# Attention outputs normalized by channel after a DMA gather, in place of TensorE transposes, in a fused transformer layer

## The diff under test

Each head's 32 columns of the V tile now hold V and ones alternately. The product then has, for each channel, a row of output and right beside it a row of sums. After ScalarE has copied a group of four heads out of PSUM (into one of two halves of `oT`), a DMA reads its 128 rows and writes them as 64 partitions with two rows each, output and sum of a channel. VectorE inverts the sums and multiplies, for 128 channels at once; ScalarE and VectorE then make the high and low parts for the projection. The entries `otok0` to `otok3`, `ont0` and `ont1` with their 18 TensorE transposes per sample are gone. The order table, the bank assignment, the place of some DMAs in the queue and the order of GpSimd's image work are new.

```diff
 ORDER = {
...
+    0: [0, 1, "xt0", "pv3", 2],
+    1: [0, 1, "xt1", "y2", 2],
+    2: [0, "low_bv", 1, "qk0", "*divide1", 2, "*high_output1"],
+    3: [0, "*low_output1", "mt1", 1, "*split", "*wo", "*scales1", "qk1", 2],
+    4: [0, "proj0", "*high0", "*tern0", "*tern2", "proj1", 1, 2, "*norm2"],
+    5: [0, "*middle0", "low01", "mt2", "pv0", 1, 2],
+    6: [0, "qk2", "*normalize2", "qk3", 1, 2, "v01"],
+    7: [0, 1, "x2t0", 2, "*tern1", "*split", "*high1", "low23", "x2t1", "*edges"],
+    8: [0, 1, 2, "pv1", "ffn0"],
+    9: [0, 1, "w1t0", "*tern3", "mt3", 2, "*middle1", "ffn1"],
+    10: [0, "ffn2", 1, 2, "low45", "ffn3", "*square0", "low67"],
+    11: [0, "*scales2", 1, "v2", "*divide0", "ffn4", "*split", "*square2", "w1t1", "*proj0", "ffn5", "*round2", 2,
+        "*square4"],
+    12: [0, 1, "w1t2", "*proj1", "ffn6", 2, "ffn7", "*square6", "scale2", "*round6"],
+    13: [0, 1, 2, "w2t0", "mt0", "pv2", "w2t1", "*norm1"],
+    14: [0, 1, 2, "*high_output0", "*low_output0", "y0", "w1t3"],
+    15: [0, "*normalize1", "w2t2", 1, 2, "*split", "w2t3", "y1"],
...
-        oT = sb("oT", [P, SP3])
-        recip = sb("recip", [P, NT, 4])
-        o_norm = sb("o_norm", [P, NT, D])
+        oT = sb("oT", [P, 2, S])
+        o_sums = sb("o_sums", [P, 2, S])
...
+            def load_outputs(g, it, n):
+
+                step_taken(sp, f"pv{g}", it)
+                if not isinstance(n, int) or n or g > 1:
+                    wait_alone(sp, o_normT_ready, n * NC + g // 2)
+                sp.dma_start(o_sums[64 * (g % 2):64 * (g % 2) + 64, :, :], oT[:, g % 2, :]).then_inc(o_loaded, 16)
...
-            def take_pv(g, it):
+            def take_pv(g, it, n):
...
-                before = f"otok{(g - 1) % 4}"
-                if g == 3:
-                    take_wait(act, before, it, back=1)
-                elif has("prev", it) or g:
-                    take_wait(act, before, it)
+                if not isinstance(n, int) or n or g > 1:
+                    wait_alone(act, o_loaded, (n * GROUPS + g - 1) * 16)
                 k = BANK_OF[name]
-                act.activation(oT[:, 0:S], bank[k][:, 0:S], ACT.Copy).then_inc(drained[k], 1)
+                act.activation(oT[:, g % 2, :], bank[k][:, 0:S], ACT.Copy).then_inc(drained[k], 1)
+
+            def high_output(n, c, it):
+
+                wait_alone(act, o_divided, n * NC + c + 1)
+                if c == 0 and has("prev", it):
+                    step_taken(act, "proj1", it)
+                act.activation(o_normT[0][:, c, 0:S], o_sums[:, 0, :], ACT.Copy).then_inc(o_normT_high, 1)
...
-                dve.memset(v_next[:, :, :, HD:HD + 1], 1.0)
-                dve.memset(v_next[:, :, :, HD + 1:32], 0.0)
+                dve.memset(v_next[:, :, :, 1:32:2], 1.0)
...
-                    v_next[:, t:t + n, :, 0:HD],
+                    v_next[:, t:t + n, :, 0:32:2],
...
-            def head_outputs(b, g, it):
...
+            def divide(n, c):
+
+                wait_alone(dve, o_loaded, (n * GROUPS + 2 * c + 2) * 16)
+                dve.reciprocal(o_sums[:, 1, :], o_sums[:, 1, :]).then_inc(recip_ready, 1)
+                wait_alone(dve, recip_ready, n * NC + c + 1)
+                dve.tensor_tensor(o_sums[:, 0, :], o_sums[:, 0, :], o_sums[:, 1, :], ALU.mult).then_inc(o_divided, 1)
+
+            def low_output(n, c):
+
+                wait_alone(dve, o_normT_high, n * NC + c + 1)
+                dve.tensor_tensor(o_normT[1][:, c, 0:S], o_sums[:, 0, :], o_normT[0][:, c, 0:S].bitcast(F32),
+                                  ALU.subtract).then_inc(o_normT_ready, 1)
...
-            def head_outputs(g, it):
-
-                step_taken(pe, f"pv{g}", it)
-
-                def fn(ps):
-                    for t in range(NT):
-                        last = pe.transpose(ps[:, t * P:(t + 1) * P], oT[:, t * P:(t + 1) * P], ident[:, :])
-                    return last
-                fill(f"otok{g}", it, fn)
...
                 if kind == "proj":
                     if n == 0:
-                        step_taken(pe, "ont0", it, back=1)
-                        step_taken(pe, "ont1", it)
+                        wait_alone(pe, o_normT_ready, it * NC)
```

More of the change, by code:

```diff
@@ L51 @@
 ORDER = {
[17 rows of a table removed]
[17 rows of a table added]
 }
-PART_OF = dict(xt="next", mt="own", qk="next", v="next", pv="own", otok="own", ont="own", proj="prev", x2t="prev",
+PART_OF = dict(xt="next", mt="own", qk="next", v="next", pv="own", proj="prev", x2t="prev",
                ffn="prev", y="prev")
@@ L74 @@
 SQUARES = {"*square0": 0, "*square2": 2, "*square4": 4, "*square6": 6}
-PART_OF.update(pv3="prev", otok3="prev", ont1="prev", mt0="next", y2="late")
+PART_OF.update(pv3="prev", mt0="next", y2="late")
 BANK_OF = {name: k for k, names in enumerate((
-    "xt0 otok3 mt1 ont1 qk1 proj0 mt2 qk3 x2t0 ffn1 pv1 mt3 otok1 v2 ffn5 ffn7 pv2 otok2 y0 low_bv low01 low45 low67 w1t2 scale2 w1t3 w2t2".split(),
-    "pv3 y2 xt1 qk0 proj1 qk2 pv0 otok0 v01 x2t1 ffn0 ffn2 ffn3 ffn4 ffn6 ont0 mt0 y1 low23 w1t0 w1t1 w2t0 w2t1 w2t3".split(),
+    "xt0 y2 mt1 qk0 proj0 mt2 qk3 x2t0 pv1 ffn2 mt3 v2 ffn5 ffn7 pv2 y1 low_bv low01 low23 low67 w1t0 w1t3 w2t1".split(),
+    "pv3 xt1 qk1 proj1 qk2 pv0 v01 x2t1 ffn0 ffn1 ffn3 ffn4 ffn6 mt0 y0 low45 w1t1 w1t2 scale2 w2t0 w2t2 w2t3".split(),
 )) for name in names}
@@ L251, in early_fusion_kernel @@
         steps_i = old_flat[:, 0:BW].bitcast(I32)
-        steps_f = o_norm[:, :, :].rearrange("p t d -> p (t d)")[:, 0:BW]
+        steps_f = xn[:, :, :].rearrange("p t d -> p (t d)")[:, 0:BW]
         relu_flat = relu_T[:, :, :].rearrange("p a b -> p (a b)")
@@ L311, in early_fusion_kernel @@
         max_loaded = [sem(f"max_loaded{g}") for g in range(GROUPS)]
+        o_loaded = sem("o_loaded")
         recip_ready = sem("recip_ready")
+        o_divided = sem("o_divided")
+        o_normT_ready = sem("o_normT_ready")
         o_normT_high = sem("o_normT_high")
@@ L410, in load_max @@
                              max_rows[:, g % 2, :]).then_inc(max_loaded[g], 16)
+            def load_outputs(g, it, n):
[3 more added lines that the diff above has]
+                sp.dma_start(o_sums[64 * (g % 2):64 * (g % 2) + 64, :, :], oT[:, g % 2, :]).then_inc(o_loaded, 16)
             def body(it):
                 nxt = it + 1
+                if has("prev", it):
+                    load_outputs(3, it, it - 1)
                 if has("own", it):
-                    load_max("mt1", 1, it)
                     step_taken(sp, "v2", it, back=1)
@@ L429, in body @@
                     sp.dma_start(out[it - 2, 2 * P:S, :], y_sb[0:TXT, 2, :]).then_inc(stored, 16)
+                if has("own", it):
+                    load_max("mt1", 1, it)
                 if has("next", it):
@@ L437, in body @@
                     load_max("mt2", 2, it)
+                    load_outputs(0, it, it)
                     wait_alone(sp, h_bias_ready, it + 1)
@@ L453, in body @@
                 if has("own", it):
+                    load_outputs(1, it, it)
                     load_max("mt3", 3, it)
@@ L461, in body @@
                     load_max("mt0", 0, it)
+                if has("own", it):
+                    load_outputs(2, it, it)
+                if has("next", it):
                     if has("own", it):
@@ L541, in body @@
                     pool.tensor_tensor(y_sb[:, :, :], y_sb[:, :, :], h_mid[:, :, :], ALU.add).then_inc(y_summed, 1)
-                if has("load", it):
-                    differences(it + 2)
                 if has("next", it):
@@ L550, in body @@
                 if has("load", it):
-                    sum_edges(it + 2)
+                    differences(it + 2)
                 if has("next", it):
@@ L560, in body @@
                 if has("load", it):
-                    image_tokens(it + 2)
+                    sum_edges(it + 2)
                 if has("next", it):
                     low_part(nxt, 1)
+                if has("load", it):
+                    image_tokens(it + 2)
                 if has("prev", it):
@@ L634, in take_general @@
                 if kind == "pv":
-                    take_pv(n, it)
+                    take_pv(n, it, it - 1 if n == 3 else it)
                 if kind == "mt":
@@ L646, in take_general @@
                     take_high(name, it, xT[0][:, n, :], xT_high)
-                if kind == "ont":
-                    take_high(name, it, o_normT[0][:, n, :], o_normT_high)
                 if kind == "x2t":
@@ L690, in body @@
                             normalize(1, x2, h_mid, it - 1, x2_ready)
+                        elif name == "*high_output0" and has("own", it):
+                            high_output(it, 0, it)
+                        elif name == "*high_output1" and has("prev", it):
+                            high_output(it - 1, 1, it)
                         elif name == "*normalize1" and has("load", it):
@@ L722, in tables @@
                 dve.memset(h_new[64:P, 2, :], 0.0).then_inc(pads_ready, 1)
```

(18 more changed lines are left out.)

## What the kernel has to compute

```python
h = concat(clip(sum(abs(conv(x))), 0, 1), txt)       # (32, 333, 256)
q, k, v = split(layernorm(h) @ W_qkv.T + b_qkv)      # 16 heads of 16
probs = softmax(q @ k.T / 4 - slope * distance)      # per head, 333 x 333
h = h + (probs @ v) @ W_out.T + b_out
h = h + ffn(layernorm(h))                            # 256 -> 1024 -> 256, ternary weights, relu squared
```

## Baseline

| What | Value |
|---|---|
| median of three runs | 1802.57 us |
| the profiled execution's own time | 1807.19 us |
| its span in the trace | 1805.4 us |
| granted TensorE clock, mean over the core's span | 0.982 |
| PE busy, whole span | 1693.1 us (94%) |
| DVE busy, whole span | 1404.8 us (78%) |
| ACT busy, whole span | 1130.5 us (63%) |
| POOL busy, whole span | 759.6 us (42%) |
| PE busy from 200 to 1700 us | 1458.69 of 1500 us, clock 1.00 |
| DVE busy from 200 to 1700 us | 1214.11 of 1500 us |
| chain that ended last | PE 60%, the DMA queue's issuing (SPq) 12%, DVE 8%, DMA 4%, ACT 4% |

### Its profile

One profiled execution on the slowest core, in us unless ns is written; L12 is line 12 of the kernel. 1 busy time (PEld: TensorE's weight loads), 2 busy tenths in 40 slices (PEclk: granted clock), 3 DMA queues, 4 the chain that ended last, 5 costly groups with the idle time before them and its releaser, 6 DMA issues.

```text
span 1805.4 us, 50736 instructions
## 1 busy us (share of the span) xinstructions
PE 1693.1 (94%) x14070; PEld 1296.7 (72%) x14070; DVE 1404.8 (78%) x5150; ACT 1130.5 (63%) x2665; POOL 759.6 (42%) x586
## 2 busy tenths in 40 slices
PE   3789999999999999999999999999999999999995
PEld 2457777777777777777777777777777777777765
DVE  5887788887888878788888878888878888787742
ACT  1366666666666666667666666666666666666661
POOL 4124544344454434445434445443434544344322
PEclk9599999999999999999999999999999999999997
DMA  4221222222122222212222212222221222222110
GB/s 118 61 87 58 84 87 87 83 75 87 55 83 86 89 80 77 79 61 87 82 88 75 83 63 78 87 85 84 76 87 55 83 86 88 80 75 72 60 40 15
DMA packets 169074, 138.42 MB, mean 77 GB/s; under 512 B 29673, under 2 KB 160283, under 8 KB 169019
## 3 DMA queue, kind: packets, MB, share of 16 engines
q1 hardware_dynamic: 169040, 138.00, 24.1%
HBM read 22.73 MB, written 10.91 MB: 19 GB/s over the span
## 4 chain that ended last, share of the span: by engine, by line
PE 60%; SPq 12%; issue 10%; DVE 8%; DMA 4%; ACT 4%; POOL 1%; DVEq 1%; ACTq 0%; POOLq 0%
PE bank L1055 28%; PE slot L1006 16%; SPq L404 11%; PE bank L1027 10%; DMA q_aug<-max_rows 3%; PE slot L1008 3%; DVE slot L795 2%; PE bank L1065 2%; ACT probsT L628 1%; PE bank L1038 1%; DVE xT_low L787 1%; ACT xT_high L596 1%; DVE qk_parts L907 1%; DVE row_max L795 1%; PE bank L1047 1%
## 5 line engine op out<-in xcount | busy, mean ns | idle before, releaser
L795 DVE CUSTOM_DVE_ANT_0 slot<-slot,dist 128x333 f32<-128x333 f32 (+1 forms) x1536 | 734.6, 528 | 86.3 <-PE slot L1006 72.1
L628 ACT ACTIVATE probsT<-slot 128x333 f32<-128x333 f32 (+1 forms) x1536 | 584.2, 444 | 260.0 <-PE slot L1008 255.2
L1006 PE MATMUL slot<-k_aug,q_aug 96*128 96x333 bf16 (+1 forms) x1536 | 354.1, 312 | 24.0 <-DMA k_aug<-qk_parts 22.8
L1006 PE MATMUL slot<-q_aug,k_aug 108*128 108x333 bf16 (+1 forms) x1536 | 348.5, 308 | 12.7 <-DMA q_aug<-max_rows 9.4
L497 POOL TENSOR_TENSOR act_T_low<-relu_T,act_T_high 128x666 fp32r<-128x666 f32 x128 | 206.9, 1616 | 186.5 <-ACT relu_T L666 98.1
L1027 PE MATMUL bank<-probsT,v_sb 128*32 128x333 f32 (+1 forms) x3072 | 242.2, 447 | 0.3 <-DVE x L871 0.3
L541 POOL TENSOR_TENSOR x<-x,h_mid 128x768 f32<-128x768 f32 x32 | 58.5, 1828 | 387.1 <-DVE x L871 387.1
L795 DVE DVE_READ_ACCUMULATOR2_ANT row_max<- 128x1 f32 (+1 forms) x1536 | 211.9, 138 | 0.0
L1008 PEld LDWEIGHTS slot<-diagonal,ident_bf 128*128 128x128 bf16 (+1 forms) x1536 | 161.0, 105 | 61.0
L1006 PEld LDWEIGHTS slot<-q_aug,k_aug 108*128 108x128 bf16 (+1 forms) x1536 | 142.5, 105 | 83.3 <-issue 33.9
L1008 PE MATMUL slot<-diagonal,ident_bf 128*128 128x128 bf16 (+1 forms) x1536 | 202.1, 212 | 0.0
(11 more groups left out here) (125 smaller groups left out, 3327.6 us busy)
## 6 DMA issues: line engine op xcount, KB each, us to landing
q_aug<-qk_parts SPq DMA_DIRECT2D x768, 41.6 KB, 2.2
k_aug<-qk_parts SPq DMA_DIRECT2D x768, 41.6 KB, 2.2
v_sb<-v_next SPq DMA_DIRECT2D x32, 768.0 KB, 4.1
h_old<-h_bias SPq DMA_DIRECT2D x32, 384.0 KB, 2.7
imgA<-x_dram SPq DMA_DIRECT2D x32, 256.0 KB, 3.9
out_dram<-x SPq DMA_DIRECT2D x32, 256.0 KB
imgB<-x_dram SPq DMA_DIRECT2D x32, 128.0 KB, 3.7
imgB<-x_dram SPq DMA_DIRECT2D x32, 112.0 KB, 2.8
```

The source lines that it names most:

```text
L628: last = act.activation(probsT[0:rows(t), h % RING, t, :], slot[k][0:rows(t), i, 0:S], ACT.Exp, scale=slope(h))
L795: last = dve.tensor_tensor_reduce(slot[k][0:rows(t), i, 0:S], slot[k][0:rows(t), i, 0:S], dist[0:rows(t), (2 - t) * P:(2 - t) * P + S], 1. ...
L1006: last = pe.matmul(slot[k][0:rows(t), i, 0:S], lhs, rhs, start=True, stop=(what == "max"))
```

## On the chip

The kernel now needs 9.2% more time.

The changed kernel takes 1967.83 us (median of four runs, 1965.7 to 1970.5) against 1803.13 us before in the same comparison: a ratio of 1.0916, 95% interval 1.0897 to 1.0935. It is 9.2% slower, where 3% faster was forecast. The profiled execution took 1965.7 us, its span is 1963.9 us.

The account below looks back on a forecast made before the run. The prediction took TensorE to bound the kernel: 1802.6 us less 63 us for the transposes gave 1739 us, and 8 us given back for stalls made 1747 us, with a range of 1718 to 1790 us.

Parts of the forecast that it names:

- What bounds the kernel: TensorE was said to bound the kernel, busy 1458.69 of 1500 us, with its work 60% of the chain that ended last.
- The saving of the transposes: On TensorE, 576 transposes removed: 63 us off, from six triples in 32 samples at 0.33 us each; 95 us at most.
- The reciprocal's length: On VectorE, a reciprocal of 333 elements would take about 2.1 us, at 5.9 ns for each further element.
- 8 us given back for stalls: Score slots are not emptied while VectorE divides; 8 us were added to the time for TensorE's stalls.
- VectorE's total, near 90% busy: VectorE would end some 3 us per sample busier, near 90% of the shorter iteration, and stay below TensorE.
- 2.4 us more issuing: Four added DMAs per sample, 0.59 us per issue, would cost their queue about 2.4 us more issuing per sample.
- The strongest way to a slower kernel: Each of 64 reciprocals stops TensorE for 2.1 us: 134 us cost, about 1874 us; chance of any slower result 0.08.

## Afterwards

### Why the prediction was wrong

The kernel became 9.2% slower because VectorE's division, a block of 2.7 us with a late gather in front of it, twice per sample keeps VectorE from emptying what TensorE has filled: TensorE stands still for 153 of 1500 us, 41 before, and 94.1 of them are waits for VectorE to empty score slots, 45.0 waits for it to empty a bank of the feed-forward part. That has two causes, the place of the gathers in SyncE's queue and the length of the reciprocals. Four kernels that all hold the new order table show it (median us; without reciprocals means that a multiplication by 1.0 stands in their place, and the outputs are not divided):

| | gathers on SyncE's queue | gathers on ScalarE's queue |
|---|---|---|
| with reciprocals | 1967.83 (the change) | 1843.71 |
| without | 1830.34 | 1758.53 |

Before, the kernel took about 1802 us. The reciprocals cost 85 us where the gathers go by ScalarE's queue (1843.71 - 1758.53), the place of the gathers 72 us where there are no reciprocals (1830.34 - 1758.53). Together they cost 209 us, 52 more than the sum of the two. The multiplications that stand in for the reciprocals took a median of 0.80 us with the gathers on ScalarE's queue and 0.33 us with them on SyncE's, for a reason that these runs do not show; TensorE waited 2 of 1500 us for VectorE there.

TensorE's time over 27 samples in the middle of each kernel, from the load of V of one sample to that of a later one, divided by 27, shows where the time goes:

| kernel | stretch, us | us per sample | TensorE busy | TensorE idle | granted clock |
|---|---|---|---|---|---|
| before | 233.13 to 1666.68 | 53.09 | 51.60 | 1.50 | 1.00 |
| the change | 247.38 to 1814.34 | 58.04 | 52.04 | 6.00 | 0.94 |
| gathers on ScalarE's queue (with reciprocals) | 234.58 to 1697.85 | 54.20 | 50.29 | 3.91 | 1.00 |
| without reciprocals (gathers on SyncE's queue) | 237.45 to 1688.06 | 53.73 | 50.78 | 2.95 | 0.98 |
| without reciprocals, gathers on ScalarE's queue | 229.44 to 1618.88 | 51.46 | 49.94 | 1.52 | 1.00 |

Against the kernel with both causes taken away, the change has 4.48 us more idle time per sample and 2.10 us more busy time for the same matmuls.

- **What bounds the kernel: right before, wrong after.** The prediction priced the change by the TensorE work that it takes out, because TensorE bounds the kernel. Before, TensorE did set the pace, with 1458.69 of 1500 us busy. The change took the pace from it: 1346.69 us at a mean clock of 0.94. A saving on the engine that bounds counts only as long as it still bounds.
- **The saving of the transposes: real, but less than the 63 us taken off.** With both causes taken away the kernel was 43 us faster than before (1758.53 against 1801.97 us). By TensorE's busy time per sample, 51.60 us before against 49.94 and 50.29 us in the two kernels with the gathers on ScalarE's queue, all at a clock of 1.00, the transposes were worth some 42 to 53 us over 32 samples. Waits for loads are not the rest: they took 26.5 of 1500 us in the kernel with both causes taken away, and no less before (total, times, longest):

```profile
PE slot L1006 <- DMA k_aug<-qk_parts: 19.6, 28, 0.8
PE slot L1006 <- DMA q_aug<-max_rows: 8.3, 27, 0.4
```

- **The reciprocal's length, 2.1 us for 333 elements, taken from a reciprocal and a cast of 12: right.** It took 2.24 us. Its slope, (2238 - 228) / (333 - 12) = 6.3 ns for each element of a row, is close to the 5.9 ns that these two short instructions had suggested, while a multiplication of the same tile took 0.51 us. The Trainium skill says in "VectorE: DVE Perf Modes", "First, the fixed hardware budget", that the reciprocal is an iterative divide with a repeat count of 8. The trace fits that, with a high price for each element; it shows neither the count nor that this is the reason.
- **The step that failed: 8 us given back for stalls.** The prediction saw that no score slot is emptied while VectorE divides, but gave back only 8 us for it, because VectorE's total, near 90% busy, stays below TensorE. VectorE was busy for 78% of the time from 200 to 1700 us, less than that. But the share says nothing about a block of 2.7 us in an engine that takes its work in order: TensorE has three score slots, spends them in that time and waits. Even with hardly a gather late, the reciprocals cost 85 us, ten times what was allowed; with the gathers late, the two stalls of each sample make up most of the 153 us in 1500.
- **The second half of that step: the DMAs were priced only as 2.4 us more issuing.** What counted was where they stand in a queue that issues in order, one about every 0.64 us. Each gather stood behind twelve loads, and for the second of each pair VectorE waited, 94.1 us in all, directly in front of the reciprocals. Moving these two forward within that queue made this wait vanish (1856.71 us), but then TensorE waited 46 of 1500 us for a load of maxima, and when that was moved, 39 us for score operands (1876.22 us). In both kernels the gather of the last group now stood ahead of its data and held the queue, for instance for 1.4 us from 995.26 us in the first of them; places in between were not tried. Taking the gathers off the queue freed both.
- **The strongest way to a slower kernel, 1874 us, named half of it.** There, reciprocals that stop TensorE for their whole length were given 134 us. The runs give 85 us without and 137 us with the late gathers in front of them. The late gathers themselves were in no sum.
- **The clock wasn't in the sum.** The late gather and the reciprocal fall into one and the same stall, 3.6 us long, and behind that the granted clock was near 0.5 for 3 to 5 us in three neighbouring samples. Taking away either cause shortened TensorE's waits for VectorE (at most 1.3 us with the gathers moved forward, 2.0 without the reciprocals) and the mean clock from 200 to 1700 us went from 0.94 to 1.00 and 0.98. From the table over 27 samples, the two causes together make TensorE busy for 2.10 us longer per sample with the same matmuls, some 67 us over 32 samples. Of the 52 us by which they cost more together than one by one, some 29 lie in that longer busy time (32 x 0.91 us) and some 21 in idle time (32 x 0.66 us). These are estimates from the table; that the longer busy time is the clock's doing is read from the lower clock beside it, and no run holds the clock alone.

### What to carry to other kernels

Work that is moved from the engine that bounds to one with spare time must also fit there in one piece: compare the length of the longest new block, with every wait in front of it, with what the buffers between the two engines hold. A new DMA costs its place in the queue, not only its issue: look at what stands ahead of it when its data are ready, and at what will then stand behind it. A DMA that stands ahead of its own data holds up all that come after it. If each reordering of a queue only moves the wait to the next load, take work off that queue.

### What was not expected of the hardware

A reciprocal of 128 x 333 took 2238 ns, more than four times a multiplication of that tile (507 ns). A gather issued by ScalarE landed a little later than one issued by SyncE: after a median of 3.4 us instead of 3.1. The Trainium skill's "DMA: Bandwidth & Descriptors", "Issuing engines are not separate DMA queues", says that issuing from several engines saves only the issuing sequencer's time, which is usually small beside the DMA itself. The two landing times agree, since the gathers themselves became no faster; that the saving is small does not hold here, where moving four issues of about 0.6 us per sample to another engine took 124 us off the time (1967.83 to 1843.71), because of what stood ahead of them and behind them in the queue.
